# The position table is split one stage earlier, and the first attention's first loads take 64 rows each on two queues

## The chip, the cores and the metric

The kernel runs on one core of a Trainium2 chip. The metric is the time of one execution on the device, in microseconds, of that core.

## What is computed

Two attention layers, a residual, a per-language adapter and a mixture of experts, for B = 4 sequences of S = 1024 tokens and D = 512 channels with 16 heads of 32. Cut to the parts that the change touches:

```python
# first attention ("aa"): dense or sparse, as a bias added to the scores
Q, K, V = x @ Wq.T + bq, x @ Wk.T + bk, x @ Wv.T + bv          # per head: 1024 x 32
y = softmax(Q @ K.T * scale + bias) @ V @ Wo.T + bo
# second attention ("ab"): relative positions, its own weights
Q, K, V = y @ Wq2.T + bq2, y @ Wk2.T + bk2, y @ Wv2.T + bv2
rel_pos = clip(pos[:, None] - pos[None, :] + 511, 0, 1022)
scores = (Q @ K.T + einsum("id,ijd->ij", Q, rel_table[rel_pos])) / sqrt(32)
x = x + softmax(scores) @ V @ Wo2.T + bo2
# then: x = x + experts(adapter(x))
```

## The kernel before

Six stages follow one another, each a block of its own with a barrier and cleared semaphores between: the first projection (buffers `pp_`, L50), the first attention (`aa_`, L740), the folded second projection (`pb_`, L464), the second attention (`ab_`, L1072), the adapter and the experts (`ex_`). Between stages the data lies in HBM. There every query and key is kept as two parts, high and low, whose sum is the value; `q_d` and `k_d` have the shape (2, 16, 128, 1024): part, group of four heads, 4 x 32 channels, tokens. A row of 1024 tokens is 4 KB.

**First attention.** One TensorE product with 128 rows does a head's scores: query rows are [high, high, low, low] and key rows [high, low, high, low], 32 rows each, in `q4` and `k4`. A unit `u` is one head of one tile of 128 queries; four heads make a tile, eight tiles a group. TensorE makes the two 512-column products of unit u (`product`, L1005), VectorE adds the bias and finds the minimum (L953), ScalarE takes the exponential (L920), TensorE turns the result of unit u-2 round (L1027, with the identity matrix), ScalarE and VectorE take it out of PSUM (L906, L970), and TensorE multiplies by the values (L1041). There are two score buffers, so the product of unit u waits for the exponential of unit u-2. The order on every engine is written out by hand.

At the start SyncE issues, per head, eight loads of 32 rows (L877 query rows and L879 key rows in turn, all counted on `first_loaded[h]`); after the first head's come the first bias tile (L826) and the identity (L883), after the fourth head's the values (L840) and two bias tiles. TensorE waits for the identity (L1062) before anything, and for `first_loaded[h]`, 128 = 8 loads of 16, before the first product of head h (L1008). Later groups are loaded by larger transfers while the group before is worked on (L830, L835).

**Folded projection.** The first attention's output weight is folded into the second attention's three input weights: TensorE transposes `wo`, ScalarE and VectorE split it into high and low (`wo_hi`, `wo_lo`), each weight is loaded by SyncE into `w_in[0]` or `w_in[1]` (L542) and split (`in_hi`, L577, and `in_lo`, L623), and TensorE makes shift products (L693, `shifted`) and the fold (L707). Then the main loop runs over 4 sequences of 24 groups, `body` = 2 halves x (4 query, 4 key, 4 value) groups; a group is 12 matmuls (L732) into one of four PSUM banks. Query and key groups leave by ScalarE (L608) and VectorE (L665), value groups by VectorE alone (L662); SyncE stores them (L555, L561), through four store buffers. At groups 6 and 18 both engines split the next rows (L593, L645).

**Second attention.** The position scores are a product of the query rows with a table `r4` of 128 x 2048 (L1552), whose rows are high, low, high, low parts of the same 32 x 2048 table. They go to `u_sb` (L1397, L1471), are stored to HBM (L1348) and read back with a skew (L1269), so that row i is moved by i columns; what lies beyond the band is filled in by GpSimd (L1258). At the start SyncE loads the identity, then the table four times into a borrowed buffer (L1314), then query and key rows (32 rows each for the high and low part, L1324) and values. ScalarE rounds the table to its high part (L1386), VectorE makes the four pieces of `r4` (L1451 and L1453), and only then may TensorE begin (L1531 and L1532). GpSimd makes the second copies of query and key rows, 16 copies (L1281), and after them goes on to the fills and skewed reads. The position product of unit w+8 wants the buffer of unit w, which the store and the fill of unit w must have left (L1404, L1405, L1468).

## Time and profile before

| | us |
|---|---|
| median of 3 runs | 4100.97 |
| lowest, highest | 4097.41, 4102.34 |
| the profiled execution | 4102.67 |
| its span, first to last instruction | 4100.7 |
| TensorE busy in the span | 3759.6 (92%) |
| VectorE, ScalarE, GpSimd busy | 2971.6, 2543.1, 966.0 |
| mean granted TensorE clock | 0.964 of full |

The profile is one execution. Its page gives busy time of each engine, 40 slices of the span, and groups of instructions; the trace behind it can be asked for the order of instructions in a stretch, for the waits of each engine, and for busy time by stretch. The stages meet at about 409 to 426 us (first projection to first attention), 1497 to 1508 (first attention to folded projection) and 1843 to 1866 us (folded projection to second attention).

### The profile page before, as it was taken

To read this page: it belongs to the slowest core of one execution; us is meant where nothing else is said; L and a number is where in the kernel's file an instruction comes from. 1 tells how busy PE (TensorE), PEld (TensorE's weight loads), DVE (VectorE), ACT (ScalarE), POOL (GpSimd) and SP (SyncE) were. 2 spreads that over 40 slices of the span, in tenths; PEclk is the share of its full clock that TensorE was granted. 3 is DMA by queue.
4 is the path that set the end of the run, shared out by engine and by line. 5 is a ranking of instruction groups with operands and counts; after the bars stand their busy time and mean duration, and the time that the engine had idled before them with its cause. 6 is when DMAs were issued, how large, how long until landed. Compare 5 with 4: busy or idle time off the path is not lost. (4 is left out here: it accounts for less than half of the span.)

```text
span 4100.7 us, 95092 instructions
## 1 busy us (share of the span) xinstructions
PE 3759.6 (92%) x33688; PEld 2828.8 (69%) x33716; DVE 2971.6 (72%) x5605; ACT 2543.1 (62%) x4612; POOL 966.0 (24%) x1390
## 2 busy tenths in 40 slices
PE   8999799999999989996999999999999996885995
PEld 4667577777777767774666666666666664664884
DVE  6665699999999963336888888888888884775234
ACT  3334688888888852225777777777777774433331
POOL 3223000000000000004444444444444441000245
PEclk9999899999999989997999999999999998996997
DMA  4555664655556423549999999999999994424468
GB/s 164 177 174 182 167 167 125 160 135 151 144 141 158 126 91 126 190 155 277 325 324 328 321 323 322 328 326 322 321 323 329 333 326 129 147 98 140 147 229 328
DMA packets 383956, 899.95 MB, mean 219 GB/s; under 512 B 68866, under 2 KB 138370, under 8 KB 383362
## 3 DMA queue, kind: packets, MB, share of 16 engines
q1 hardware_dynamic: 310114, 593.44, 44.8%
q0 software_dynamic: 71648, 297.32, 23.2%
q8 instruction: 273, 4.47, 0.5%
q10 hardware_dynamic: 1728, 3.15, 0.2%
q14 instruction: 193, 1.58, 0.1%
HBM read 504.06 MB, written 389.60 MB: 218 GB/s over the span
## 5 line engine op out<-in xcount | busy, mean ns | idle before, releaser
L1484 DVE CUSTOM_DVE_ANT_0 ab_scores<-ab_scores,ab_added 128x1024 f32<-128x1024 f32 x512 | 630.1, 1231 | 248.6 <-PE ab_scores L1564 206.7
L953 DVE CUSTOM_DVE_ANT_0 aa_scores<-aa_scores,aa_added 128x1024 f32<-128x1024 f32 x512 | 629.9, 1230 | 92.7 <-PE aa_scores L1016 92.2
L920 ACT ACTIVATE aa_prob<-aa_scores,aa_negmax 128x1024 f32<-128x1024 f32 x512 | 571.3, 1116 | 152.2 <-DVE aa_negmax L953 141.7
L1421 ACT ACTIVATE ab_prob<-ab_scores,ab_negmax 128x1024 f32<-128x1024 f32 x512 | 570.7, 1115 | 111.6 <-DVE ab_negmax L1484 97.6
L1544 PE MATMUL ab_bank<-ab_ident,ab_prob 128*128 128x128 f32 x4096 | 620.0, 274 | 12.5 <-DVE ab_u_sb L1471 2.3
L1552 PE MATMUL ab_bank<-ab_r,ab_q 128*128 128x384 f32 (+2 forms) x1152 | 518.4, 459 | 82.8 <-DVE ab_r L1453 22.6
L1544 PEld LDWEIGHTS ab_bank<-ab_ident,ab_prob 128*128 128x128 f32 x4096 | 500.8, 141 | 131.0 <-DVE ab_u_sb L1471 31.7
L1027 PE MATMUL aa_bank<-aa_ident,aa_prob 128*128 128x128 f32 x4096 | 533.7, 273 | 1.0 <-DVE aa_probT L970 1.0
L1027 PEld LDWEIGHTS aa_bank<-aa_ident,aa_prob 128*128 128x128 f32 x4096 | 479.9, 141 | 72.3 <-issue 2.3
L1269 POOL DMA_DIRECT2D ab_added<-position_scores x512 | 274.5, 536 | 732.1 <-DMA position_scores<-ab_u_sb 541.1
L1397 ACT ACTIVATE ab_probT<-ab_bank 128x512 f32<-128x512 f32 x512 | 304.8, 595 | 151.6 <-PE ab_bank L1544 148.0
L1016 PE MATMUL aa_scores<-aa_k,aa_q 128*128 128x512 f32 x1024 | 373.6, 446 | 27.0 <-DMA aa_ident<-in_ident 17.0
L1397 ACT ACTIVATE ab_u_sb<-ab_bank 128x384 f32<-128x384 f32 (+2 forms) x640 | 333.2, 521 | 99.2 <-PE ab_bank L1552 91.9
L1552 PEld LDWEIGHTS ab_bank<-ab_r,ab_q 128*128 128x128 f32 x1152 | 218.1, 190 | 233.4 <-ACT ab_probT L1397 143.7
L1564 PE MATMUL ab_scores<-ab_k,ab_q 128*128 128x512 f32 x1024 | 359.8, 433 | 2.2 <-ACT ab_prob L1421 2.2
L970 DVE COPY aa_probT<-aa_bank 128x512 f32<-128x512 f32 x512 | 350.6, 685 | 2.1 <-PE aa_bank L1027 2.1
L1495 DVE COPY ab_probT<-ab_bank 128x512 f32<-128x512 f32 x512 | 350.3, 684 | 2.1 <-PE ab_bank L1544 1.6
L1471 DVE COPY ab_u_sb<-ab_bank 128x384 f32<-128x384 f32 (+2 forms) x512 | 306.1, 598 | 20.3 <-PE ab_bank L1552 12.8
L528 POOL DMA_DIRECT2D pb_x_in<-attended x8 | 6.0, 755 | 1316.0 <-issue 1091.8
L906 ACT ACTIVATE aa_probT<-aa_bank 128x512 f32<-128x512 f32 x512 | 303.2, 592 | 9.6 <-PE aa_bank L1027 6.9
L1580 PE MATMUL ab_oT<-ab_probT,ab_v 128*32 128x128 f32 x8192 | 303.5, 278 | 0.8 <-DVE ab_o_sb L1461 0.8
L1041 PE MATMUL aa_oT<-aa_probT,aa_v 128*32 128x128 f32 x8192 | 302.9, 277 | 0.8 <-DVE aa_o_sb L962 0.8
(279 smaller groups left out, 6229.2 us busy)
## 6 DMA issues: line engine op xcount, KB each, us to landing
position_scores<-ab_u_sb SPq DMA_DIRECT2D x512, 132.0 KB, 5.7
aa_added<-prior_bias SPq DMA_DIRECT2D x128, 512.0 KB, 3.6
ab_added<-position_scores POOLq DMA_DIRECT2D x128, 512.0 KB, 8.0
position_scores<-ab_u_sb SPq DMA_DIRECT2D x512, 116.0 KB, 4.7
ab_added<-position_scores POOLq DMA_DIRECT2D x128, 448.0 KB, 6.0
position_scores<-ab_u_sb SPq DMA_DIRECT2D x512, 100.0 KB, 4.2
ab_added<-position_scores POOLq DMA_DIRECT2D x128, 384.0 KB, 5.4
position_scores<-ab_u_sb SPq DMA_DIRECT2D x512, 84.0 KB, 3.7
```

The lines of the kernel that those rows point to most:

```text
L920: act.activation(prob[u % NP][:, :], scores[u % 2][:, :], ACT.Exp, bias=negmax[:, u % 4:u % 4 + 1], scale=-1.0, accum_out=den[:, tt % 2, h ...
L953: dve.tensor_tensor_reduce(out=dst[:, :], in0=dst[:, :], in1=added[tt % NADD][:, :], scale=-SCALE, scalar=3e38, op0=ALU.add, op1=ALU.min, ...
L970: dve.tensor_copy(probT[tt % 2][:, h, 4:8, :], bank[slot(x, 1)][:, :].rearrange("p (k n) -> p k n", k=4)).then_inc(left[1], 1)
L1016: last = pe.matmul(scores[u % 2][:, c:c + CH], query, k4[s][:, h, c:c + CH], start=True, stop=True)
L1027: last = pe.transpose(bank[slot(x, half)][:, j * P:(j + 1) * P], prob[x % NP][:, a:a + P], ident[:, :])
L1397: act.activation(dst, src, ACT.Copy).then_inc(left["act"], 1)
L1421: act.activation(prob[u % NP][:, :], scores[u % 2][:, :], ACT.Exp, bias=negmax[:, u % 4:u % 4 + 1], scale=-1.0, accum_out=den[:, tt % 2, h ...
L1484: dve.tensor_tensor_reduce(out=dst[:, :], in0=dst[:, :], in1=added[u % NADD][:, :], scale=-SCALE, scalar=3e38, op0=ALU.add, op1=ALU.min, a ...
L1495: dve.tensor_copy(probT[tt % 2][:, h, 4:8, :], bank[slot(("T", x, 1), last)][:, :].rearrange("p (k n) -> p k n", k=4))\
L1544: ins = pe.transpose(where[:, j * P:(j + 1) * P], prob[n % NP][:, a:a + P], ident[:, :])
L1552: ins = pe.matmul(where[:, 0:width], q4[s][:, h, t * P:(t + 1) * P], r4[:, a:a + width], start=True, stop=True)
L1564: last = pe.matmul(scores[u % 2][:, c:c + CH], query, k4[s][:, h, c:c + CH], start=True, stop=True)
```

## The change

Two edits. In the first: the tensor `r4` is allocated around both the folded projection and the second attention. The folded projection's SyncE, after the third input weight's load, waits until the second input weight has been split and used for its shift product, and loads the table four times into `w_in[0]`. ScalarE rounds it into `wo_hi` at group 10 of sequence 0; VectorE writes the four pieces of `r4` at groups 0, 3, 6 and 9 of sequence 1. The second attention loses its four table loads, the rounding, the four pieces and TensorE's wait for them.

In the second: at the start of the first attention SyncE issues the identity first, and then per head two query loads of 64 rows; ScalarE issues, per head, two key loads of 64 rows. Each new load reads its 64 rows with a source pattern of three levels, an outer count of 2 over 32 rows of 1024: the query loads read the same 32 rows twice (step 0), the key loads read the high and the low part. TensorE waits for four loads per head, not eight.

The diff, without blank lines:

```diff
@@ -461,7 +461,8 @@
                 turn(B - 1, True)
-def folded_projection_block(nc, io, tag, source, weights, biases, q_d, k_d, v_d):
+def folded_projection_block(nc, io, tag, source, weights, biases, q_d, k_d, v_d, r4):
+
@@ -505,6 +506,9 @@
         chunk_done = [m.sem(f"chunk_done{s}") for s in range(2)]
         group_done, hi_done, bank_free = m.sem("group_done"), m.sem("hi_done"), m.sem("bank_free")
         stored = [m.sem(f"stored{i}") for i in range(NST)]
+        table_loaded, table_hi_done = m.sem("table_loaded"), m.sem("table_hi_done")
+        table = w_in[0][:, :, :].rearrange("p k n -> p (k n)")
+        table_hi = wo_hi[:, :, :].rearrange("p k n -> p (k n)")
         passed = io["passed"]
@@ -544,6 +548,12 @@
                     if n == 0:
                         for c, col in enumerate(biases):
                             sp.dma_start(cols[:, c, :], col).then_inc(cols_loaded, 16)
+                sp.wait_ge(in_lo_done, 2)
+                sp.sem_inc(passed)
+                sp.wait_ge(shifted, 2)
+                sp.sem_inc(passed)
+                for part in range(4):
+                    sp.dma_start(table[part * DH:(part + 1) * DH, :], io["relT"]).then_inc(table_loaded, 16)
                 for b in range(B):
                     for g, (s, name, j) in enumerate(body):
                         i = g % NST
@@ -601,6 +611,9 @@
                             split(b, 1)
                         if g == 3 * GT // 4 and b + 1 < B:
                             split(b + 1, 0)
+                        if b == 0 and g == 10:
+                            act.wait_ge(table_loaded, 64)
+                            act.activation(table_hi, table, ACT.Identity).then_inc(table_hi_done, 1)
                         if name == "v":
                             continue
                         act.wait_ge(stored[g % NST], b * (32 * GT // NST) + (32 * (g // NST) + ONE))
@@ -655,6 +668,15 @@
                             split(b, 1)
                         if g == 3 * GT // 4 and b + 1 < B:
                             split(b + 1, 0)
+                        if b == 1 and g in range(0, 12, 3):
+                            part = g // 3
+                            rows = slice(part * DH, (part + 1) * DH)
+                            dve.wait_ge(table_hi_done, 1)
+                            if part % 2 == 0:
+                                dve.tensor_copy(r4[rows, :], table_hi[rows, :].bitcast(F32))
+                            else:
+                                dve.tensor_tensor(r4[rows, :], table[rows, :], table_hi[rows, :].bitcast(F32),
+                                                  ALU.subtract)
                         src = bank[g % NBANK][:, :]
                         if name == "v":
                             dve.wait_ge(stored[g % NST], b * (32 * GT // NST) + (32 * (g // NST) + ONE))
@@ -871,16 +893,14 @@
                     if t == 3 and tt > NQ:
                         store_o(it, g - 1)
+                sp.dma_start(ident[:, :], io["ident"]).then_inc(consts, 16)
                 for h in range(HG):
-                    for g in range(4):
-                        rows = slice(g * DH, (g + 1) * DH)
-                        sp.dma_start(q4[0][rows, h, :].bitcast(F32),
-                                     q_d[(0, 0, 1, 1)[g], 0, h * DH:(h + 1) * DH, :]).then_inc(first_loaded[h], 16)
-                        sp.dma_start(k4[0][rows, h, :].bitcast(F32),
-                                     k_d[(0, 1, 0, 1)[g], 0, h * DH:(h + 1) * DH, :]).then_inc(first_loaded[h], 16)
+                    for part in range(2):
+                        sp.dma_start(q4[0][2 * part * DH:2 * (part + 1) * DH, h, :].bitcast(F32),
+                                     bass.AP(q_d.tensor, (part * NI * P + h * DH) * S, [[0, 2], [S, DH], [1, S]]))\
+                            .then_inc(first_loaded[h], 16)
                     if h == 0:
                         load_bias(0, 0)
-                        sp.dma_start(ident[:, :], io["ident"]).then_inc(consts, 16)
                 load_values(0, 0)
                 for tt in range(1, NADD - 1):
                     load_bias(0, tt)
@@ -930,6 +950,11 @@
                     if u < NU or not last:
                         exponential(it, u)
+                for h in range(HG):
+                    for again in range(2):
+                        act.dma_start(k4[0][2 * again * DH:2 * (again + 1) * DH, h, :].bitcast(F32),
+                                      bass.AP(k_d.tensor, h * DH * S, [[NI * P * S, 2], [S, DH], [1, S]]))\
+                            .then_inc(first_loaded[h], 16)
                 act.wait_ge(primed, 1)
                 for u in range(ROT + LAG):
                     step(0, u)
@@ -1005,7 +1030,7 @@
                 def product(it, u, first=False):
                     s, t, h, tt = parts(u)
                     if first and u < HG:
-                        pe.wait_ge(first_loaded[h], 16 * 8)
+                        pe.wait_ge(first_loaded[h], 16 * 4)
                     elif u % GU == 0:
                         n = passes(it, u // GU) + s
                         pe.wait_ge(in_loaded[s], n * (16 * 8))
@@ -1069,7 +1094,7 @@
                     step(B - 1, u, last=True)
-def relative_block(nc, io, tag, q_d, k_d, v_d, o_d, skew_d):
+def relative_block(nc, io, tag, q_d, k_d, v_d, o_d, skew_d, r4):
@@ -1210,11 +1235,8 @@
         bank = [m.ps(f"bank{i}", [P, 512]) for i in range(NRING)]
         oT = m.ps("oT", [P, 512])
-        table = probT[0][:, :, :, :].rearrange("p h k n -> p (h k n)")
-        r_in, r_hi = table[:, 0:RELW], table[:, RELW:2 * RELW].bitcast(F32R)
-        r4 = m.sb("r4", [P, RELW], F32R)
         u_sb = [m.sb(f"u_sb{i}", [P, UW]) for i in range(NUS)]
-        r_hi_done, r4_done, filled = m.sem("r_hi_done"), m.sem("r4_done"), m.sem("filled")
+        filled = m.sem("filled")
         u_stored = [m.sem(f"u_stored{i}") for i in range(NUS)]
         passed = io["passed"]
         consts = m.sem("consts")
@@ -1231,7 +1253,6 @@
         rden_done, rden_ready, o_ready = m.sem("rden_done"), m.sem("rden_ready"), m.sem("o_ready")
         rT_ready, o_done = m.sem("rT_ready"), m.sem("o_done")
         o_stored = [m.sem(f"o_stored{s}") for s in range(2)]
-        NC = 5
         primed = m.sem("primed")
         from_one = slot_done + [added_done, o_done, filled] + list(left.values()) + u_stored + o_stored
@@ -1310,8 +1331,6 @@
             @block.sync
             def _(sp):
                 sp.dma_start(ident[:, :], io["ident"]).then_inc(consts, 16)
-                for g in range(4):
-                    sp.dma_start(r_in[g * DH:(g + 1) * DH, :], io["relT"]).then_inc(consts, 16)
                 def load_part(s, i, n):
@@ -1382,8 +1401,6 @@
             @block.scalar
             def _(act):
                 act.wait_ge(primed, 1)
-                act.wait_ge(consts, 16 * NC)
-                act.activation(r_hi, r_in, ACT.Identity).then_inc(r_hi_done, 1)
                 def take(it, item, last):
                     act.wait_ge(ring_ready, it * RT + (at[last][item] + 1))
@@ -1443,16 +1460,6 @@
             @block.vector
             def _(dve):
                 dve.wait_ge(primed, 1)
-                dve.wait_ge(consts, 16 * NC)
-                dve.wait_ge(r_hi_done, 1)
-                for g in range(4):
-                    rows = slice(g * DH, (g + 1) * DH)
-                    if g % 2 == 0:
-                        dve.tensor_copy(r4[rows, :], r_hi[rows, :].bitcast(F32)).then_inc(r4_done, 1)
-                    else:
-                        dve.tensor_tensor(r4[rows, :], r_in[rows, :], r_hi[rows, :].bitcast(F32),
-                                          ALU.subtract).then_inc(r4_done, 1)
-
                 def normalise(it, tt):
                     n, t = tt // HALF, tt % HALF
                     if t == 0:
@@ -1528,8 +1535,7 @@
             @block.tensor
             def _(pe):
-                pe.wait_ge(consts, 16 * NC)
-                pe.wait_ge(r4_done, 4)
+                pe.wait_ge(consts, 16)
                 def into_ring(it, item, last=False):
                     kind, n, c = item
@@ -2521,12 +2527,13 @@
     io["passed"] = nc.alloc_semaphore("passed")
     prior_projection_block(nc, io, bias_d, q_d, k_d, v_d)
     prior_attention_block(nc, io, "aa", q_d, k_d, v_d, o_d, bias_d)
-    folded_projection_block(
-        nc, io, "pb",
-        lambda b, s: o_d[bass.ds(b * NG, NG), :, s * CH:(s + 1) * CH].rearrange("k p n -> p k n"),
-        (io["aWo"], io["bWq"], io["bWk"], io["bWv"]), (io["abv"], io["abo"], io["bbq"], io["bbk"]),
-        q2_d, k2_d, v2_d)
-    relative_block(nc, io, "ab", q2_d, k2_d, v2_d, o2_d, skew_d)
+    with nc.sbuf_tensor("position_table", [P, RELW], F32R) as r4:
+        folded_projection_block(
+            nc, io, "pb",
+            lambda b, s: o_d[bass.ds(b * NG, NG), :, s * CH:(s + 1) * CH].rearrange("k p n -> p k n"),
+            (io["aWo"], io["bWq"], io["bWk"], io["bWv"]), (io["abv"], io["abo"], io["bbq"], io["bbk"]),
+            q2_d, k2_d, v2_d, r4)
+        relative_block(nc, io, "ab", q2_d, k2_d, v2_d, o2_d, skew_d, r4)
     adapter_block(nc, io, o2_d, x1_d, y_d, route_d)
     routed_block(nc, io, x1_d, y_d, route_d, z_d, out_d)
```

## Rows read from the trace of the kernel before

**Rows 1.** The page: the span, busy time by engine, the granted TensorE clock by slice

```profile
span 4100.7 us, 95092 instructions
...
PE 3759.6 (92%) x33688; PEld 2828.8 (69%) x33716; DVE 2971.6 (72%) x5605; ACT 2543.1 (62%) x4612; POOL 966.0 (24%) x1390
...
PEclk9999899999999989997999999999999998996997
```

**Rows 2.** Waits, 409 to 447 us: engine and line, awaited, us in total, times, longest

```profile
PE aa_scores L1016 <- DMA aa_ident<-in_ident: 17.0, 1, 17.0
...
PE aa_scores L1016 <- DMA aa_k<-k_parts: 8.7, 3, 3.5
```

**Rows 3.** Timeline, 400 to 447 us: start, us, engine, line, operation [idle before <- releaser]

```profile
417.34 0.34 SPq L877 DMA_DIRECT2D aa_q<-q_parts  x1
...
421.44 0.43 SPq L883 DMA_DIRECT2D aa_ident<-in_ident  x1
...
425.85 1.19 PE L1016 MATMUL aa_scores<-aa_k,aa_q 128*128 128x512 f32 x2 [16.96 <-DMA aa_ident<-in_ident]
...
428.62 1.28 ACT L920 ACT_TABLE_LOAD   x1 [24.20 <-DVE aa_negmax L953]
...
430.44 1.22 PE L1016 MATMUL aa_scores<-aa_k,aa_q 128*128 128x512 f32 x2 [3.40 <-DMA aa_k<-k_parts]
...
432.59 0.42 SPq L879 DMA_DIRECT2D aa_k<-k_parts  x1
...
435.21 1.22 PE L1016 MATMUL aa_scores<-aa_k,aa_q 128*128 128x512 f32 x2 [3.55 <-DMA aa_k<-k_parts]
...
439.93 1.22 PE L1016 MATMUL aa_scores<-aa_k,aa_q 128*128 128x512 f32 x2 [1.80 <-DMA aa_k<-k_parts]
...
442.51 1.20 PE L1016 MATMUL aa_scores<-aa_k,aa_q 128*128 128x512 f32 x2
```

**Rows 4.** Busy time by stretch: us, PE, PEld, DVE, ACT, POOL, clock, DMA share, GB/s

```profile
427.00:429.00 2.00, 0.04 (x1) 0.00 (x0) 1.29 (x2) 0.38 (x1) 0.00 (x0) 0.50 1.02 219
...
443.00:445.00 2.00, 2.00 (x9) 1.71 (x8) 1.69 (x2) 1.27 (x3) 0.00 (x0) 0.50 1.01 401
...
4000.00:4020.00 20.00, 19.13 (x96) 15.61 (x96) 11.11 (x16) 6.52 (x12) 14.83 (x16) 1.00 1.04 409
```

**Rows 5.** Issues of transfers, 417 to 433 us: count, KB each, median us to landing

```profile
aa_q<-q_parts SPq DMA_DIRECT2D x16, 128.0 KB, 5.3
```

**Rows 6.** Waits, 1843 to 1892 us

```profile
PE ab_bank L1552 <- DVE ab_r L1453: 22.6, 1, 22.6
```

**Rows 7.** Timeline, 1832 to 1895 us

```profile
1848.10 1.82 SPq L1314 DMA_DIRECT2D ab_probT<-in_relT  x4
...
1855.24 1.91 ACT L1386 ACTIVATE ab_probT<-ab_probT 128x2048 fp32r<-128x2048 f32 x1 [22.28 <-DMA ab_probT<-in_relT]
...
1860.02 1.69 POOL L1281 CAST ab_q<-ab_q 32x1024 fp32r<-32x1024 f32 x1 [127.07 <-DMA ab_q<-q_parts]
...
1862.82 3.01 DVE L1453 TENSOR_TENSOR ab_r<-ab_probT 32x2048 fp32r<-32x2048 f32 x1
1863.95 2.78 POOL L1281 CAST ab_q<-ab_q 32x1024 fp32r<-32x1024 f32 x1 [0.26 <-POOL ab_q L1281]
...
1865.94 0.98 PE L1552 MATMUL ab_bank<-ab_r,ab_q 128*128 128x384 f32 x2 [22.57 <-DVE ab_r L1453]
...
1873.79 1.04 POOL L1281 CAST ab_k<-ab_k 32x1024 fp32r<-32x1024 f32 x1 [0.26 <-POOL ab_q L1281]
...
1882.87 1.03 POOL L1281 CAST ab_k<-ab_k 32x1024 fp32r<-32x1024 f32 x1 [0.26 <-POOL ab_k L1281]
...
1884.18 0.50 POOL L1258 COPY ab_added<-ab_u_sb 128x384 f32<-128x384 f32 x1 [0.28 <-POOL ab_k L1281]
```

**Rows 8.** Busy time by stretch in the folded projection, and its row split by line

```profile
1540.00:1560.00 20.00, 20.00 (x82) 15.17 (x82) 4.63 (x6) 3.13 (x6) 0.00 (x0) 1.00 0.00 0
1560.00:1843.00 283.00, 273.64 (x1176) 220.56 (x1174) 92.91 (x132) 64.63 (x99) 4.49 (x6) 0.99 0.50 170
...
L645 DVE SCALAR_TENSOR_TENSOR pb_x_lo<-pb_x_in,pb_cols,pb_x_hi 128x512 fp32r<-128x512 f32 x32 | 21.9, 748 | 14.5 <-ACT pb_x_hi L593 14.5
```

## What the change does to the time: the prediction

> **What bounds the kernel now.** I read the page first: TensorE is busy for 92% of the span [rows 1], so time can only be won or lost where it stands still. The chain of waits on the page covers only the last stage, so it says nothing of the two places that the change touches. I therefore read the waits of each engine around the two stage changes, then the timeline there for the order of events, then the busy time by stretch for the state of the DMA engines.
>
> At the first change of stage (position 409 to 447 us) TensorE stands idle for 17.0 us until the identity matrix has landed, and then 8.7 us more in three waits for key rows [rows 2]. The timeline shows how: SyncE issues its first load at 417.34, the identity only at 421.44, because eight row loads and a bias tile stand before it; TensorE begins at 425.85. The products of the next three heads begin at 430.44, 435.21 and 439.93, some 4.7 us apart, and that of the next tile at 442.51, 2.6 us on and without waiting for a transfer [rows 3]. One head is eight transfers of 32 rows of 4 KB, 1.05 MB. 1.05 MB in 4.7 us is 223 GB/s, and the stretch 427 to 429 shows just that: 219 GB/s, at a DMA share of 1.02 [rows 4]. So this start waits for transfers that have all 16 engines busy, not for SyncE: a head's eight issues take only eight times 0.46 us, 3.7 us, and each transfer lands a median of 5.3 us after its issue [rows 5].
>
> At the second change of stage TensorE is idle for 22.6 us until VectorE has made the position table [rows 6]. The four table loads are issued from 1848.10 and the query loads stand behind them. ScalarE's split begins at 1855.24, VectorE's last piece runs from 1862.82 for 3.01 us, and TensorE starts at 1865.94. GpSimd, meanwhile, can begin to copy query and key rows only at 1860.02; its last copy begins at 1882.87, and the first fill at 1884.18 frees what the position products wait for [rows 7].
>
> **The change, part one: the table.** What leaves the second attention: four loads, one ScalarE pass (1.91 us), four VectorE pieces. The table wait then ends nothing; what is late next is GpSimd's row copying. The four table loads are 1.05 MB into 32 rows each, and the two query loads behind them are as many bytes into rows of the same kind, so the query rows should land when the table did, at about 1855.2, and not at 1860.02: 4.8 us earlier. Then GpSimd makes 16 copies. The eight key copies, beside an idle VectorE, begin at 1873.79 to 1882.87, seven steps, 1.30 us each; the first of all, beside VectorE's pieces, took 1.69 us and the third 2.78 [rows 7]. With VectorE idle 16 times 1.30 is 20.8 us, so the first fill comes at 1876.1 and not at 1884.18: **8.1 us won**. The key rows must have landed by the ninth copy, at 1865.6; behind the query rows they need 4.8 us more, so 1860. TensorE's first product would start after two copies, at about 1857.9. If the copies don't quicken, 4.8 is won; I find nothing that would win more than 8.2, since all the rest of this start stands behind the copies in order. Nothing is won if another transfer delays the query rows.
>
> What comes into the projection: SyncE waits for the second weight's split and its shift product, then issues four loads. These waits stand behind the load of the last weight and ahead of the stores of the main loop, and they end with work that ends before 1540. The DMA engines stand still from 1540 to 1560 [rows 8], so four loads of 0.46 us and 4.8 us of transfer are covered; if that cover were gone, the stores would be late by 4.8 us, which is less than the 8.8 us that three free store buffers give. ScalarE's pass of 1.91 us stands among groups of the value projection, in which it has nothing else to do, and it is busy for 64.63 us of 283 there. VectorE takes four pieces of at most 3.01 us, each between two evictions, and is busy for 92.91 us of 283 [rows 8]. A PSUM bank is wanted again four groups later, and a group takes 283/96, or 2.9 us; the worst place is the third piece, beside the row split of four times 0.75 us [rows 8]: 3.0 + 1.2 + 0.75 is 5.0 us against 8.8 us of three free banks. So nothing is charged; without the cover it would be the 7 us of the four pieces. Net of part one: -8.1 us, bounds -8.2 and 0.
>
> **The change, part two: the first loads.** Bytes stay: 16 transfers of 64 rows take the place of 32 of 32 rows, half of them issued by ScalarE, which is idle until 428.62 [rows 3]; eight issues at SyncE's 0.46 us are 3.7 us and cost it nothing. The identity comes first, so TensorE's wait for it goes; the first head's rows are late next. What is new is the form of the source. Before, it is 32 rows; now it is an outer count of 2 (a step of zero for the queries, the step from high to low part for the keys) over 32 rows. To occupy 16 engines a transfer has to be cut into parts somewhere. The transfers of the stretches read here have an outermost count of 32 or 128, which 16 divides, and they keep the share near 1.0 [rows 4]. If the cut is made at the outermost count, a count of 2 gives two parts, and each of these transfers runs on two engines, with fourteen idle. No row of this trace shows a transfer with so small a count, so I bound it from both sides.
>
> If 16 engines work on it: the bytes ahead of the fourth head are 4.19 + 0.52 + 0.07, or 4.78 MB, which at 222 GB/s take 21.5 us, as now, so the end of the wait doesn't move (more on this below). If two work on it: each must move half of 4.19 MB and its sixteenth of the bias tile and the identity, 2.13 MB. The rate of one engine lies between 409/16, or 25.6 GB/s, of the stretch 4000 to 4020, whose transfers have 128 rows, and 219/16, or 13.7 GB/s, of the stretch 427 to 429, where 16 engines crowd into 32 rows [rows 4]. That gives 83 to 156 us. Two engines alone, fed by two queues that stand at different rows, are nearest to the first row; a tenth of the difference in time per byte goes on top because the two halves move in step: 91 us. The trace now has the fourth head at 439.93 after 21.5 us of transfer, so transfers count from 418.4 with all latencies in it, and the fourth head comes at 418.4 + 91, or 509.4: **69.5 us lost**. The heads would come some 22 us apart, at 440, 463, 486 and 509. Behind them the bias and value loads wait in SyncE's queue, on the same two engines, for their sixteenths, a further 3 us that the next tile's 2.6 us of TensorE work covers nearly. Nothing later gives this back: from 447 on the stage is held by its engines, not by loads.
>
> The Trainium skill, "DMA: Bandwidth & Descriptors", section "Why a DMA increments its semaphore by 16 and not by 1", states that a transfer is split over the largest number of engines up to 16 that divides the slowest dimension of both sides, and its rules for authors name a leading zero-stride broadcast as a case that holds a DMA to that few engines; by that rule the loss above stands, and without it part two costs nothing. No run here shows it yet.
>
> **Sum.** 69.5 less 8.1 is +61.4 us on the profiled span of 4100.7 us [rows 1], some 4162. The execution lasted 4102.67 us, 2.0 more than its span and 1.7 above the median of 4100.97, which I take as the base: 4100.97 + 61.4 is **4162 us**.
>
> **The rivals.** *Two engines in each other's way.* One engine writes rows 0 to 31 and the other rows 32 to 63 in step; the crowding of the row at 219 GB/s may be just this. Then all of the transfer goes at 13.7 GB/s: 156 us, the fourth head at 574, +134.5 - 8.1 is +126, 4227 us. For it: half speed is what this trace shows on 32 rows. Against it: two queues at different rows keep one engine's packets apart from the other's. The forecast shades into it. *All 16 engines work on the new form* (this is the other side: faster). Cutting goes by rows and not by the outer count; it decides from nine engines on, since nine times 25.6 is 230 GB/s and 4.78 MB pass in 21.5 us again. Then the first product starts some 2 us earlier without the wait for the identity, but the fourth head waits for the same bytes at the same rate: part two gives 0 to -1, in all 4092 us. *The same with both halves at once*: the two queues write rows 0 to 63 and 64 to 127 at one time, and the rate is the 401 GB/s of the stretch 443 to 445 [rows 4]; the heads are then ahead of the engines, and TensorE's fifth product comes at the pace of 2.6 us per head plus the table load of 1.28 us, at about 432 and not 442.51: -10 - 8.1, 4083 us. The Trainium skill, "SBUF — State Buffer", section "Door 1: The DMA port swizzle", says that 64 partitions reach the same ports as 32; with 16 engines that would make it 4092 and not 4083. *The table's move does nothing*: something else holds the query rows at 1860; 0 for part one, so 4170 beside two engines.
>
> **How the numbers follow.** Two engines near full rate 0.62 (4148 to 4185); two engines in each other's way, wholly or in part, 0.23 (4185 to 4232); 16 engines, same rate, 0.10 (4089 to 4098); 16 engines and both halves 0.05 (4081 to 4089). The trace has no transfer with a small outer count; the chances lean to two engines because the pattern written in the diff has nowhere else to be cut first. The range reaches over both two-engine cases and the loss of part one's win, down to 4140 and up to 4235; it leaves out the 0.15 of the 16-engine cases. Under 0.2%, 8.2 us, a measurement of this kernel can't be told from no change. Slower 0.85; faster by over 8.2 us: the 0.05 and some half of the 0.10 and a little more, 0.11; within, 0.04.
>
> **What the profile after would show.** Right: in the first start a DMA share of about 0.13 at about 50 GB/s for some 90 us, TensorE's waits for query or key rows of near 20 us each, no wait for the identity; in the second start no ScalarE or VectorE table pass, GpSimd's first copy near 1855 and its first fill near 1876, some 8 us less between the projection's last product and the first fill. Wrong: a share near 1.0 between 418 and 440 (then 16 engines), heads 40 us apart (then they crowd), a wait of TensorE for a PSUM bank in batch 1 of the projection (then VectorE's pieces aren't covered), or GpSimd's first copy still near 1860.

## The result, and the profile after

The changed kernel takes 4154.22 us (median of 4 runs, 4153.24 to 4164.57), the kernel before 4099.29 us (median of 4, 4097.41 to 4102.34). The ratio is 1.0135, with a 95% interval of 1.0122 to 1.0147: 54.9 us more. The profiled execution lasted 4154.96 us, so it stands for the median well. The forecast was 4162 us.

The page of the kernel after, to be read beside [rows 1]:

```profile
span 4153.1 us, 95106 instructions
...
PE 3760.9 (91%) x33716; PEld 2825.2 (68%) x33716; DVE 2971.7 (72%) x5605; ACT 2543.6 (61%) x4612; POOL 958.9 (23%) x1390
...
PEclk9999599999999998998999999999999998996998
```

TensorE is busy for 1.3 us more, on a span 52.4 us longer: the loss is standing still, not work. The fifth slice (415 to 519 us) has a granted clock of 5 where it had 8, as TensorE hardly works there. So the first attention's start is where to look. Its timeline (start, us, engine, line, operation, idle time before it and what ended that), to be read beside [rows 3]:

```profile
414.57 0.34 SPq L896 DMA_DIRECT2D aa_ident<-in_ident  x1
414.59 46.15 ACTq L955 DMA_DIRECT2D aa_k<-k_parts  x8
...
416.22 0.70 SPq L848 DMA_DIRECT2D aa_added<-prior_bias  x1
416.97 52.50 SPq L899 DMA_DIRECT2D aa_q<-q_parts  x6
...
441.16 1.19 PE L1041 MATMUL aa_scores<-aa_k,aa_q 128*128 128x512 f32 x2 [35.05 <-DMA aa_k<-k_parts]
443.99 1.23 DVE L978 CUSTOM_DVE_ANT_0 aa_scores<-aa_scores,aa_added 128x1024 f32<-128x1024 f32 x1 [37.08 <-DMA aa_added<-prior_bias]
...
460.83 1.28 ACT L940 ACT_TABLE_LOAD   x1 [59.19 <-issue]
...
463.70 1.22 PE L1041 MATMUL aa_scores<-aa_k,aa_q 128*128 128x512 f32 x2 [21.35 <-DMA aa_q<-q_parts]
...
484.47 1.22 PE L1041 MATMUL aa_scores<-aa_k,aa_q 128*128 128x512 f32 x2 [19.54 <-DMA aa_q<-q_parts]
...
502.72 1.22 PE L1041 MATMUL aa_scores<-aa_k,aa_q 128*128 128x512 f32 x2 [15.33 <-DMA aa_q<-q_parts]
...
505.30 1.20 PE L1041 MATMUL aa_scores<-aa_k,aa_q 128*128 128x512 f32 x2
```

The wait for the identity is gone; four waits for rows of 35.05, 21.35, 19.54 and 15.33 us stand there instead. The stage's first issue came at 414.57 and not at 417.34, so I count from it: the four heads begin 26.6, 49.1, 69.9 and 88.2 us after it, where they began 8.5, 13.1, 17.9 and 22.6 us after [rows 3]. The fourth head is **65.6 us later**, and the next tile follows it by 2.6 us, as before.

Busy time by stretch there (us, then each engine, the granted clock, the DMA share, GB/s), beside [rows 4]:

```profile
420.00:440.00 20.00, 0.00 (x0) 0.00 (x0) 0.00 (x0) 0.00 (x0) 0.00 (x0) 0.50 0.13 52
460.00:480.00 20.00, 1.22 (x2) 0.50 (x2) 1.29 (x2) 3.69 (x5) 0.00 (x0) 0.50 0.13 53
485.00:495.00 10.00, 2.40 (x10) 1.74 (x8) 1.98 (x3) 1.80 (x3) 0.00 (x0) 0.50 0.13 52
495.00:497.00 2.00, 0.00 (x0) 0.00 (x0) 0.00 (x0) 0.00 (x0) 0.00 (x0) 0.50 0.29 76
497.00:499.00 2.00, 0.00 (x0) 0.00 (x0) 0.00 (x0) 0.00 (x0) 0.00 (x0) 0.50 0.95 283
499.00:501.00 2.00, 0.00 (x0) 0.00 (x0) 0.00 (x0) 0.00 (x0) 0.00 (x0) 0.50 1.01 240
```

A share of 0.13 is 2 of 16 engines. They move 52 to 53 GB/s, 26 each, to about 496; then all 16 are busy, with what had been waiting for its turn (the bias tiles). Two short bursts interrupt this, one behind the issue of the bias tile (416.22 us), the other behind that of the values (469.51 to 479.11 us). Their place and their size suggest that they are the parts of these two tiles that fall to the other fourteen engines:

```profile
418.00:420.00 2.00, 0.00 (x0) 0.00 (x0) 0.00 (x0) 0.00 (x0) 0.00 (x0) 0.50 0.66 221
480.00:482.00 2.00, 0.00 (x0) 0.00 (x0) 0.00 (x0) 0.00 (x0) 0.00 (x0) 0.50 0.88 236
```

The second attention's start, beside [rows 7]:

```profile
1911.65 0.35 SPq L1333 DMA_DIRECT2D ab_ident<-in_ident  x1
1912.04 0.90 SPq L1343 DMA_DIRECT2D ab_q<-q_parts  x2
...
1919.31 1.03 POOL L1302 CAST ab_q<-ab_q 32x1024 fp32r<-32x1024 f32 x1 [122.45 <-DMA ab_q<-q_parts]
...
1921.77 0.98 PE L1558 MATMUL ab_bank<-position_table,ab_q 128*128 128x384 f32 x2 [14.49 <-POOL ab_q L1302]
...
1939.06 1.03 POOL L1302 CAST ab_k<-ab_k 32x1024 fp32r<-32x1024 f32 x1 [0.26 <-POOL ab_k L1302]
1940.37 0.50 POOL L1279 COPY ab_added<-ab_u_sb 128x384 f32<-128x384 f32 x1 [0.28 <-POOL ab_k L1302]
```

No table pass is left, TensorE waits for GpSimd's query copies, and the copies stand 1.30 us apart from the first to the last, but for one step of 1.6 us after the fourth, which is there before the change too. From the stage's first issue to GpSimd's first copy it is 7.7 us where it was 12.3, and from the end of the projection's last product (1907.28) to the first fill 33.1 us where it was 40.8: **7.7 us won**.

65.6 less 7.7 is 57.9 us; the span is 52.4 longer. The rest, -5.5 us, I don't put down to the change: 2.8 lie ahead of 414.57, in a stage that it doesn't touch (the first issue stands at 414.4 to 417.3 in the profiles of this case, whichever edit is in the kernel), 3.6 behind the second attention, the projection took 1.7 more (see its item further down), and the remaining 0.8 is spread thin. Between the sixth score product and the first attention's end nothing changed: 1051.4 us, before 1051.6. Nothing was given back there.

### The profile page after: what moved, and what is told of

Same layout as the page of the kernel before. It is cut to its first block and busy times, and to the rows that moved or that the text cites. A ratio compares the mean times of both kernels' runs of the same rounds, so it can differ in the third digit from the quotient of the medians.

```text
span 4153.1 us, 95106 instructions
## 1 busy us (share of the span) xinstructions
PE 3760.9 (91%) x33716; PEld 2825.2 (68%) x33716; DVE 2971.7 (72%) x5605; ACT 2543.6 (61%) x4612; POOL 958.9 (23%) x1390
## 5 line engine op out<-in xcount | busy, mean ns | idle before, releaser
L1558 PE MATMUL ab_bank<-position_table,ab_q 128*128 128x384 f32 (+2 forms) x1152 | 516.6, 457 | 75.1 <-POOL ab_q L1302 19.6
L1558 PEld LDWEIGHTS ab_bank<-position_table,ab_q 128*128 128x128 f32 x1152 | 217.6, 189 | 227.5 <-ACT ab_probT L1414 143.9
```

The lines of the kernel that those rows point to most:

```text
L1558: ins = pe.matmul(where[:, 0:width], q4[s][:, h, t * P:(t + 1) * P], r4[:, a:a + width], start=True, stop=True)
```

## The experiments

The theory: an outer count of 2 in the source lets two DMA engines work, and that is the whole loss; the table's move wins 8 us. The rivals: the second queue, the new order or ScalarE's part costs the time; the engines crowd; the table's move wins by the missing loads alone. Each experiment is set against runs of the kernel before that were taken along with it, hence its slightly different medians (4100.86, 4099.42, 4101.55).

**Each edit alone.** In table_only the first loads are as before:

```diff
-                    for part in range(2):
-                        sp.dma_start(q4[0][2 * part * DH:2 * (part + 1) * DH, h, :].bitcast(F32), ...
+                    for g in range(4):
+                        rows = slice(g * DH, (g + 1) * DH)
+                        sp.dma_start(q4[0][rows, h, :].bitcast(F32), ...
+                        sp.dma_start(k4[0][rows, h, :].bitcast(F32), ...
```

> Edit: the position table's move alone; the first attention's loads stand as in the kernel before. Theory (the table's move wins what GpSimd's copies start earlier): from the projection's last matmul to the first fill 33.1 us as in the changed kernel, not 40.8; the projection's main loop unchanged; 4099 - 8 = 4091 us (4089 to 4094). Rival (the pieces put into the projection cost TensorE time there, as a reading of the changed kernel's projection, 1.7 us longer, may suggest): 4093 or more, and batch 1 of the projection longer than batches 2 and 3.

4090.51 us against 4100.86; ratio 0.9969 (0.9958 to 0.998). The heads begin 8.6, 13.3, 18.1 and 22.9 us after the first issue, and the second start is 7.7 us shorter. The interval begins at 8.2 us won; why 7.7 lies half a microsecond outside it stays open.

In loads_only the table is made where it was:

```diff
-                for part in range(4):
-                    sp.dma_start(table[part * DH:(part + 1) * DH, :], io["relT"]).then_inc(table_loaded, 16)
...
+                for g in range(4):
+                    sp.dma_start(r_in[g * DH:(g + 1) * DH, :], io["relT"]).then_inc(consts, 16)
```

> Edit: the first attention's new first loads alone; the table is split in the second attention as before. Theory: the fourth head's product starts some 88 us after the first issue of that stage, not 22.6; +65 us, 4164 us (4160 to 4168), with a DMA share of 0.13 for 80 us. Rival (the two edits act on each other, say by the buffer allocated around both stages): a time off 4099 + 55 + 8 = 4162 by more than 3 us.

4167.35 us against 4100.86; 1.0161 (1.0146 to 1.0176), so 66.5 us lost. The heads begin at 26.9, 49.5, 70.3 and 88.9. By the mark set beforehand, more than 3 us off 4162, this would be an interaction of the two edits. I don't take it for one, since that mark was finer than these runs resolve (the interval here is 6 us wide on each side): 66.5 less the 10.4 of table_only is 56.1, and together they made 54.9.

**Two queues, identity first, the old form.** Queries on SyncE and keys on ScalarE, but 32 plain rows each:

```diff
-                        act.dma_start(k4[0][2 * again * DH:2 * (again + 1) * DH, h, :].bitcast(F32),
-                                      bass.AP(k_d.tensor, h * DH * S, [[NI * P * S, 2], [S, DH], [1, S]]))\
+                        act.dma_start(k4[0][rows, h, :].bitcast(F32),
+                                     k_d[(0, 1, 0, 1)[g], 0, h * DH:(h + 1) * DH, :]).then_inc(first_loaded[h], 16)
```

> Edit to the changed kernel: the first loads again as 32 rows each, plain rows as source, but identity first, query rows on SyncE and key rows on ScalarE. Theory (the form of the source, an outer count of 2, costs the time; queue and order do not): all 16 engines work again, share near 1.0 at about 220 GB/s, the fourth head some 22 us after the first issue, 4091 us (4088 to 4093). Rival one (issuing from ScalarE or splitting over two queues is what costs): 4110 or more, with ScalarE's issues spread over tens of us. Rival two (two queues raise the rate): fourth head 13 us after the first issue, 4083 us.

4091.26 us, 0.9978 (0.9965 to 0.9991) of 4100.86; the fourth head at 22.7. By stretch:

```profile
425.00:430.00 5.00, 0.00 (x0) 0.00 (x0) 1.29 (x2) 2.49 (x3) 0.00 (x0) 0.50 1.04 242
```

All 16 engines again. Neither the queues nor the order cost anything, and they win nothing at the fourth head either: the second head comes at 15.7, later than from one queue (13.1), most likely as the rows of more heads are in flight at once. What is left of the second edit is the form of the transfers: 64 rows, in three levels with 2 in front. Which part of the form it is, the outer count below shows.

**The halves beside each other.** SyncE loads rows 0 to 63 and ScalarE 64 to 127, in 32 rows each, to see if the 401 GB/s of [rows 4] can be had:

```diff
-                    for g in range(4):
+                    for g in (0, 1):
...
+                    for g in (2, 3):
+                        rows = slice(g * DH, (g + 1) * DH)
+                        act.dma_start(q4[0][rows, h, :].bitcast(F32), ...
```

> Edit to the changed kernel: 32-row loads, SyncE issues those into rows 0 to 63 (query and key), ScalarE those into rows 64 to 127. Theory one (at 220 GB/s the engines wait on rows of the buffer that are too few at a time, and transfers into the two halves of the buffer pass beside each other): 350 to 400 GB/s, the fourth product no longer waits for rows, 10 us less than by theory two: 4082 us (4079 to 4085). Theory two (transfers of 32 rows go at 220 GB/s whatever stands beside them): 4091 us, as with the queues parted by query and key.

4091.17 us, 0.9974 (0.9963 to 0.9985); the fourth head at 21.4.

```profile
430.00:435.00 5.00, 1.22 (x2) 0.50 (x2) 1.29 (x2) 2.74 (x4) 0.00 (x0) 0.50 1.05 273
```

273 GB/s is an eighth more than the 242, not the 401 that I had taken as possible. At the fourth head it is worth about 1.3 us; the total does not show it.

**The outer count.** The same 64-row transfers and queues, only the source is cut otherwise: 2 blocks of 32 rows, 4 of 16, 8 of 8, 16 of 4, with a gap of 8 rows between blocks. The first head group is then computed from other rows; all else is the same work. The edit of the key loads in outer4:

```diff
-                                      bass.AP(k_d.tensor, h * DH * S, [[NI * P * S, 2], [S, DH], [1, S]]))\
+                                      bass.AP(k_d.tensor, h * DH * S, [[24 * S, 4], [S, 16], [1, S]]))\
```

> Edit to the changed kernel: the first loads keep 64 rows, two queues and 4 KB rows, but the source's outer count of 2 steps over other rows (32 rows, a gap, 32 rows) and none is read twice; the first head group is then computed from other rows than the reference's. Theory (the outer count sets how many engines work): as the changed kernel, the fourth product 88 us after the stage's first issue, share 0.13. Rival (the step of zero, rows read twice, or the long step between the parts is what is slow): well under 88 us.

> Edit: as outer2, with an outer count of 4 over 16 rows; first head group computed from other rows. Theory: four engines, share 0.25, some 104 GB/s, the fourth product 42 to 46 us after the stage's first issue, 4113 us. Rival (64 rows in three levels go to two engines whatever the count, or the size of the destination matters): 88 us again.

> Edit: as outer2, with an outer count of 8 over 8 rows; first head group computed from other rows. Theory: eight engines, share 0.5, up to 205 GB/s, the fourth product 22 to 27 us after the first issue; 13.7 GB/s an engine as in the crowded stretch of before would make it 40. 4091 to 4097 us.

> Edit: as outer2, with an outer count of 16 over 4 rows; first head group computed from other rows. Theory: all 16 engines, share 1.0, near 220 to 260 GB/s as with 32-row loads on two queues, the fourth product 20 to 23 us after the first issue, 4090 us; ScalarE's eight issues then take 4 to 5 us and not 46. Rival (64 rows are faster than 32 by themselves): under 18 us.

| outer count | us (kernel before: 4099.42) | fourth head, us after the first issue | DMA share | GB/s |
|---|---|---|---|---|
| 2 | 4160.79 | 88.1 | 0.13 | 53 |
| 4 | 4118.05 | 51.3 | 0.26 | 104 |
| 8 | 4101.09 | 35.1 | 0.51 to 0.52 | 170 to 192 |
| 16 | 4091.81 | 22.5 | 1.04 | 247 |

Each is one run, and nine runs of one kernel here (rows32_two_queues) lie between 4082.33 and 4101.16, so the reading rests on the fourth head and the share, and the total only goes along. By stretch, of outer4, outer8 and outer16 in turn:

```profile
425.00:430.00 5.00, 0.00 (x0) 0.00 (x0) 0.00 (x0) 0.00 (x0) 0.00 (x0) 0.50 0.26 104
```

```profile
435.00:440.00 5.00, 1.22 (x2) 0.50 (x2) 1.29 (x2) 1.21 (x2) 0.00 (x0) 0.50 0.52 192
```

```profile
425.00:430.00 5.00, 0.54 (x2) 0.00 (x0) 1.29 (x2) 0.23 (x1) 0.00 (x0) 0.50 1.04 247
```

The share is the outer count over 16 at each step, and the fourth head follows it: this is the cause, shown. With 2, nothing depends on whether the same rows are read twice (88.1 here, 88.2 in the changed kernel). The times of 4 and 8 were expected too low (the fourth head at 42 to 46 and 22 to 27 us; it came at 51.3 and 35.1). The rate of one engine isn't constant: 26 GB/s with 2 and 4 of them, 21 to 24 with 8, 15 with 16, and with 4 and 8 the fourth head also came later than the bytes at that rate would have it (4.26 MB at 104 GB/s are 41 us, it came at 51). The bias and value transfers, cut over 16 engines, share the busy ones; this is likely the reason, but no run shows it alone. The last step also shows that 64 rows in one transfer load as fast as 32: 22.5 us against 22.7. The Trainium skill, "SBUF — State Buffer", section "Door 1: The DMA port swizzle", has 64 partitions reach the same ports as 32, and this pair agrees.

**All on SyncE.** Does it cost anything that ScalarE issues, and is held for 46 us by it?

```diff
+                        sp.dma_start(k4[0][2 * part * DH:2 * (part + 1) * DH, h, :].bitcast(F32),
+                                     bass.AP(k_d.tensor, h * DH * S, [[NI * P * S, 2], [S, DH], [1, S]]))\
...
-                        act.dma_start(k4[0][2 * again * DH:2 * (again + 1) * DH, h, :].bitcast(F32),
```

> Edit to the changed kernel: the same 64-row loads with their outer count of 2, but all issued by SyncE, query and key in turn; ScalarE issues none. Theory (two engines carry all bytes, and ScalarE's being held for 46 us lies beside that): the fourth product again 88 us after the first issue, 4154 us (4150 to 4158), the first exponential some 15 us earlier than in the changed kernel. Rival one (ScalarE held by its issues costs): 4148 or less. Rival two (one queue keeps two engines less busy than two queues do, packets longer than 159 ns or gaps between them): over 95 us for the fourth product, 4162 or more.

4156.4 us against 4101.55; 1.0129 (1.0113 to 1.0144). The fourth head begins at 89.4.

```profile
439.11 4.80 SPq L902 DMA_DIRECT2D aa_k<-k_parts  x1
...
444.33 1.28 ACT L943 ACT_TABLE_LOAD   x1 [41.24 <-DVE aa_negmax L976]
```

ScalarE's table load now comes right behind the first head, 28.3 us after the first issue and not 46.3, and nothing is won by it. Being held costs nothing here, because the fourth head's rows come last in any case.

**Why the table's move wins.** table_loads_kept is table_only with the four table loads still ahead of the query loads, into a buffer that nobody reads; ScalarE and VectorE only wait for them:

```diff
+                for g in range(4):
+                    sp.dma_start(unused[g * DH:(g + 1) * DH, :], io["relT"]).then_inc(unused_loaded, 16)
```

> Edit to table_only: the second attention again loads the table four times ahead of the query rows, into a buffer in which nothing reads it; the table in use is still the projection's. Theory (4.8 of the 8 us are the query rows' earlier landing, the rest GpSimd's copies going at full speed beside an idle VectorE): GpSimd's first copy 12.4 us after the stage's first issue and not 7.7, copies still 1.30 us apart, the first fill 38 us after the projection's last matmul (41.2 before, 33.5 with the change), 4095 us. Rival (all of it is the loads' order): 41 us, 4099.

4095.12 us against 4101.55; 0.9986 (0.9977 to 0.9995).

```profile
1846.68 0.34 SPq L1332 DMA_DIRECT2D ab_ident<-in_ident  x1
...
1858.94 1.03 POOL L1301 CAST ab_q<-ab_q 32x1024 fp32r<-32x1024 f32 x1 [127.00 <-DMA ab_q<-q_parts]
1860.23 1.03 POOL L1301 CAST ab_q<-ab_q 32x1024 fp32r<-32x1024 f32 x1 [0.26 <-POOL ab_q L1301]
```

The interval leaves out the rival, by which nothing would be won. The first copy stands 12.3 us behind the first issue, as before the change, but the copies go at 1.29 us from the first. From the projection's end to the first fill it is 37.7 us, between 40.8 and 33.1. Of the 7.7 us, 4.6 come from the loads and 3.1 from the copies' pace. That VectorE's pieces had slowed them is read from the order of events: the copies of 1.69 to 2.78 us in [rows 7] stand beside the pieces and those behind them take 1.03; no run has the pieces there without the loads.

**Half the bytes.** Each row is loaded once, and VectorE and ScalarE copy it to its second place (table moved, plain rows, two queues):

```diff
+                            dve.tensor_copy(q4[0][(g + 1) * DH:(g + 2) * DH, h, :],
+                                            q4[0][g * DH:(g + 1) * DH, h, :].bitcast(F32)).then_inc(queries_copied, 1)
...
+                            act.activation(k4[0][(2 + g) * DH:(3 + g) * DH, h, :],
+                                           k4[0][g * DH:(g + 1) * DH, h, :].bitcast(F32), ACT.Copy)\
```

> Edit to the changed kernel: per head four loads of 32 rows (high and low, query and key; SyncE rows 0 to 31, ScalarE the others), half the bytes; VectorE copies the two query parts, ScalarE the two key parts into the other rows. Theory (the start is bound by bytes through the transfer engines): 2.7 MB at 220 to 265 GB/s are 10 to 12 us, the heads some 3.5 us apart, the fourth product 17 to 20 us after the first issue and not 22.9, 4086 us (4083 to 4090). Rival (the engines' own first units, 2.6 us each, and the copies in their queues then hold it): 21 us or more, 4090.

4088.84 us against 4101.55; 0.9968 (0.9956 to 0.998). The heads begin at 7.8, 13.3, 18.0 and 21.3:

```profile
427.15 2.13 ACT L964 ACTIVATE aa_k<-aa_k 32x1024 fp32r<-32x1024 f32 x2 [3.44 <-DMA aa_k<-k_parts]
...
429.42 1.19 PE L1054 MATMUL aa_scores<-aa_k,aa_q 128*128 128x512 f32 x2 [4.38 <-ACT aa_k L964]
```

This was expected at 17 to 20 us for the fourth head, and 21 or more was the rival's mark; it came at 21.3. The wait for bytes became a wait for copies, which stand in line with the exponentials and the bias on their engines. It beats both kernels of the change, but by no more than table_only does (0.9969), whose edit is the smaller one.

## Why the prediction was right, and where it was off

- **Two engines.** Right: share 0.13, 52 to 53 GB/s, four waits of 15 to 35 us, none for the identity. By the rule of the Trainium skill, "DMA: Bandwidth & Descriptors", section "Why a DMA increments its semaphore by 16 and not by 1", the engines are the largest number up to 16 that divides the slowest dimension of both sides; the four steps of the outer count agree with it. The two 16-engine rivals fell with the share of 0.13. In outer16 the condition of the first holds, and its time with it: 4091.81 us, where it gave 4092. The second had the two queues write different halves at one time, but in the diff both go through rows 0 to 63 and then 64 to 127, each in its own buffer; it is rows32_by_halves that tests it, with 273 GB/s and not 401. What the forecast cites against it, that 64 partitions reach the same ports as 32, holds for rows 0 to 63; the same section, "Door 1: The DMA port swizzle" of the Trainium skill's "SBUF — State Buffer", puts rows 64 to 127 on other ports, so by that sentence alone the rival could still have been right. The run decides it.
- **The size of the loss.** 69.5 us were forecast and 65.6 came. The term that was mis-sized is the tenth for crowding in the 91 us. The two engines' 4.26 MB at the measured 52.5 GB/s take 81 us, slightly under the lower bound of 83; there was no crowding between them, and the rival that lived by it fell. Counted as in the forecast, from 1.1 us behind the first issue (415.7), those 81 us end at 496.8, and about there the DMA share does leave 0.13. The fourth head came 6 us later, in the stretch in which all 16 engines are busy with other transfers; that these held its last rows up is read from the trace, and no run takes it apart. The forecast had these only behind the fourth head, at 3 us. So 91 stood for 81 and 6, and that the sum came so near is in part luck: the 10 us too many for the transfer cover the 6 that weren't seen.
- **The spacing.** 22 us apart was forecast for all; it was 22.5, 20.8 and 18.3, and the first head was late (26.6 us behind the first issue, the forecast had 22.7), most likely since later heads' rows already share the two engines with it.
- **Eight issues on ScalarE.** Forecast at 3.7 us and no cost. They took 46.15 us, and the exponential's table load waited for them until 460.83. The cost was nothing all the same, for another reason than the one given: not because they are short, but because the fourth head's rows come later still (the run with SyncE alone).
- **The bias tile.** Not seen by the forecast: VectorE's first step waited until 443.99 for it, as its sixteenths on the two slow engines stand behind the rows. It ended 18 us ahead of the next product and cost nothing.
- **The table.** -8.1 forecast, -7.7 read in the stage: 4.6 from the loads (forecast 4.8) and 3.1 from the copies (3.3). The forecast took all 16 steps at 1.30 us; the one of 1.6 us is most of that last difference. table_loads_kept parts the two.
- **The projection.** Forecast at no cost. From the start of its first product to that of its last it was 337.1 us, before 335.4. The other kernels with the moved table have 335.0 to 339.5 by the same marks, and loads_only, without it, has 336.8. It isn't a price of the pieces: the main loop, in which they stand, takes 270.8 us here from its first product to its last, 270.2 before and 271.6 in loads_only, which has none. The other 1.0 us lies ahead of the loop, in the fold, where the granted clock fell for a while in the changed kernel, though TensorE was busy throughout. The stretches are of after, before and outer2 in turn:

```profile
1600.00:1610.00 10.00, 10.00 (x45) 8.28 (x45) 3.56 (x3) 1.68 (x3) 0.00 (x0) 0.83 0.45 105
```

```profile
1538.00:1548.00 10.00, 10.00 (x53) 8.57 (x54) 3.67 (x3) 2.05 (x3) 0.00 (x0) 1.00 0.01 2
```

```profile
1601.00:1611.00 10.00, 10.00 (x55) 8.62 (x55) 3.75 (x4) 2.35 (x3) 0.00 (x0) 1.00 0.45 107
```

outer2 has the table's loads at the same place and keeps the full clock (its projection is the one of 335.0), so the loads don't bring the fall about by themselves; what does stays open. Between 1665 and 1895 us, the main loop, TensorE's only wait in its products is this one (engine, line, awaited, us, times, longest), and it was there before:

```profile
PE pb_bank L754 <- issue: 1.8, 7, 0.3
```

The table's loads and passes, from the timeline and from the groups by line (busy us, mean ns, and idle us ahead):

```profile
1601.62 1.74 SPq L556 DMA_DIRECT2D pb_w_in<-in_relT  x4
```

```profile
L678 DVE TENSOR_TENSOR position_table<-pb_w_in,pb_wo_hi 32x2048 fp32r<-32x2048 f32 x2 | 4.6, 2285 | 0.1
...
L676 DVE CAST position_table<-pb_wo_hi 32x2048 fp32r<-32x2048 f32 x2 | 2.4, 1211 | 0.0
...
L616 ACT ACTIVATE pb_wo_hi<-pb_w_in 128x2048 fp32r<-128x2048 f32 x1 | 1.9, 1902 | 0.0
```

The sum was +61.4; the two parts as measured make +57.9, and the runs +54.9. The base was off as well: the forecast took 4100.97, and the median of four runs is 4099.29.

## What to carry to other kernels

Look at the count in the outermost level of a transfer's pattern before counting its bytes (the runs here varied it in the source; the destination had 64 rows throughout): halving the number of transfers by putting a small count in front cost 65.6 us on 4.2 MB, and the same 64 rows with 16 in front cost nothing. Look in the busy time by stretch for a DMA share that is a plain fraction of 16 with idle engines around it. And where a set-up step moves to an earlier stage, ask for each of its parts (loads ahead of other loads, passes beside other passes) what it had held up; here the queue order was worth more than the passes.

## What the hardware did that I had not expected

- **The issuing queue is held by slow transfers.** Eight issues of 256 KB took ScalarE's queue 46.15 us with 2 engines at work, 14.27 with 4, 6.54 with 8 and 5.34 with 16; all that stands behind them on the engine waits, a table load too. In the run on SyncE alone a steady issue took 4.8 us.
- **Whoever comes behind pays too.** A tile cut over all 16 engines lands only when its sixteenths on the two slow ones have had their turn: in the stretch 409 to 515 us the value load took 34.4 us from issue to landing, though its burst on the other engines was over by 484, and the share was mostly 0.13. The first bias tile is alike: issued at 416.22, its burst at 418 to 420, and VectorE waited for it until 443.99.

```profile
aa_v<-values SPq DMA_DIRECT2D x1, 512.0 KB, 34.4
```

- **Half the engines don't give half of a steady rate.** 8 engines moved 170 to 192 GB/s and 16 moved 247, both into blocks of 64 rows: twice the engines gave 29 to 45% more. So the loss by a small outer count is steep from 4 down (51 and 88 us for the fourth head) and milder above (35 and 22.5).
